# Another order of work inside each step of a hand-scheduled attention kernel

## The chip, the cores and the metric

The kernel runs as one program on one core of a Trainium2 chip. The metric is the device time of one execution in microseconds (us); before and after the change it is compared by medians over runs on the same chip. Engines are named TensorE (PE in the profile, PEld for its weight loads), VectorE (DVE), ScalarE (ACT), GpSimd (POOL) and SyncE (SP, which issues most transfers).

## The reference, cut to what matters

One layer of a transformer on x of 4 batches x 1024 rows x 512 columns: attention with 16 heads of 128, keys and values from a latent of 128 columns, and a mixture of experts behind it. Only the attention is touched.

```python
x_ = layernorm(x)                       # rows of 512
q = rmsnorm(x_ @ wq)                    # 16 heads of 128, rope on the first 64
latent = x_ @ w_kv_down                 # 128 columns
k = rmsnorm(concat(rope(latent @ w_k_rope), latent @ w_k_nope))
p = softmax(causal(q @ k.T / sqrt(128)))
x = x + concat_heads(p @ (latent @ wv)) @ wo
```

Products are made in three passes (hi*hi, hi*lo, lo*hi) of operands that are split into a high and a low part. So each tile that TensorE writes and later multiplies with again is read twice out of PSUM: ScalarE writes the high part, then VectorE subtracts it and writes the low part.

## The kernel before

The attention goes over 4 batches and, within one, over 8 pairs of heads. One pair of one batch is a round; 32 rounds follow each other. A round has 16 steps u: step u stands for query tile 7 - u//2 (128 rows) and head u%2 of the pair, so the score rows shrink from 1024 keys in steps 0 and 1 to 128 in steps 14 and 15. In step u the kernel makes the softmax of u, the scores of u+1, and transposes the probabilities of u-2.

Between these, work of other kinds is laid into fixed steps by tables written by hand (`values_at`, `outs_at`, `project_at`, `turn_qk_at`, `stats_at`, in `attention_bodies`, from L185):

- `values` (4 per round): transposed probabilities of four steps times the latent.
- `out` (8 per round, t = 7 to 0): values times the merged wv*wo, a first and a second half for the two heads. Each half is three matmuls into one bank, and VectorE adds it into the accumulator `at_acc` (L720). Tiles 1 and 0 and the last `values` of a round lie in steps 2 to 5 of the next one.
- `project` (8 per round): queries and keys of the next round for one tile, 15 matmuls. ScalarE then makes four sums of squares (L602), VectorE multiplies the bank by the norm's weights into `at_qk` (L656), which frees the bank, and GpSimd makes the reciprocal root, scales the rows and turns them by the rope tables (L497 to L518).
- `turn_qk` (8 per round): the transposes of one projected tile (L764); ScalarE and VectorE write `at_qkT_hi` and `at_qkT_lo`.
- In a batch's last round also the layer norm of the next batch for eight tiles: `stats` (VectorE, then GpSimd's reciprocal root, L487 and L490), `normal` (VectorE, L694: subtract and multiply), `turn_x` (transposes, L770), `lat` (the product that makes the latent) and `turn_lat` (its transposes).

What sets the order: each engine runs one list of steps, in order and without looking ahead. PSUM has two banks `at_misc` for `values`, `out`, `project` and `lat`, and two banks `at_turn` for all transposes; each kind of bank is used in strict turn, so a use waits until the use before the last has been read by both ScalarE and VectorE (`free_bank`, `free_turn`). A tile of 5 to 8 blocks of probabilities takes two `at_turn` banks, one of up to 4 blocks takes one. `at_slot` has two banks, one for each head's scores.

There are seven bodies of steps: the prologue (layer norm, latent and queries of the first batch), `first_round`, `batch_start` (3 times), `regular` (6 per batch, a loop on the chip, 24 in all), `batch_end` (3 times, the rounds that carry the layer norm), `last_round`, and a tail.

A step of TensorE before is in this order: values, turn_qk, turn_lat, probabilities, turn_x, lat, out, project, scores. VectorE: the row maximum of u, the projection's multiply of the step before, values, turn_qk, turn_lat, probabilities, stats, turn_x, normal, lat, out. ScalarE: turn_qk, turn_lat, probabilities, exponentials, turn_x, lat, project, with exponentials and values ahead of all where the step has values.

Of the kernel before, what the change touches and what calls it, by code (L numbers as in the profile page):

```python
# [15 lines left out]
P = 128  # L16
# [127 lines left out]
class Body:  # L144


    def __init__(self, steps):
        self.steps = steps
        self.misc, self.turns = {}, {}
        for step in steps:  # L150
            for what, n, back in step:
                if what in ("values", "project", "lat"):
                    self.misc[what, n] = len(self.misc)
                if what == "out":
                    for h in range(2):
                        self.misc[what, n, h] = len(self.misc)
                if what in ("turn_qk", "turn_x", "turn_lat"):
                    self.turns[what, n] = len(self.turns)
                if what == "probs":
                    for c in range(len(key_chunks(tile_of(n)))):  # L160
                        self.turns[what, n, c] = len(self.turns)
# [22 lines left out]
def attention_bodies():  # L184
    values_at = {GROUP * n + GROUP + 2: n for n in range(GROUPS)}  # L185
    outs_at = {8: [7], 9: [6], 12: [5], 13: [4], 15: [3, 2], 16 + 4: [1], 16 + 5: [0]}
    project_at = {1: [0], 3: [1], 5: [2], 7: [3], 9: [4], 10: [5], 11: [6], 12: [7]}
    turn_qk_at = {4: [0], 6: [1], 8: [2], 10: [3], 12: [4], 13: [5], 14: [6], 15: [7]}
    stats_at = {0: [0, 1], 1: [2], 2: [3], 3: [4, 5], 4: [6], 5: [7]}
# [3 lines left out]
    def softmax(u, after):  # L193
        step = []
        if u < STEPS and u in values_at:
            step.append(("values", values_at[u], 0))
        if after and u + STEPS in values_at:
            step.append(("values", values_at[u + STEPS], 1))
        return step

    def body(after, heads, fresh, split):
        steps = []
        for u in range(STEPS):
            step = softmax(u, after)
# [40 lines left out]
    for u in range(6):  # L245
        step = softmax(u, True)
        step += [("probs", u - 2 + STEPS, 1)] if u < 2 else []
        tail_steps.append(step + [("out", t, 1) for t in outs_at.get(u + STEPS, [])])
# [5 lines left out]
def attention(nc, x, w_kv_down, q_norm_rows, k_norm_rows, cos, sin, w_hi_dram, w_lo_dram, x2_dram):  # L254
# [4 lines left out]
    with ExitStack() as ctx:  # L259
# [128 lines left out]
        def _(sp):  # L388
# [35 lines left out]
            def step(body, index, r, misc0, turn0, misc_odd, turn_odd, b):  # L424
# [14 lines left out]
                for what, n, back in s:  # L439
# [3 lines left out]
                    if what == "out":  # L443
# [13 lines left out]
                if body is batch_start and index == 6:  # L457
# [8 lines left out]
        def _(pool):  # L466
# [14 lines left out]
            def step(body, index, r, misc0, turn0, misc_odd, turn_odd, b):  # L481
                s = body.steps[index]
                for what, n, back in s:
                    if what == "stats":
# [6 lines left out]
                            .then_inc(ln_rstd_ready, 1)  # L491
                    if what == "project":
# [31 lines left out]
        def _(act):  # L524
# [6 lines left out]
            def step(body, index, r, misc0, turn0, misc_odd, turn_odd, b):  # L531
# [31 lines left out]
                valued = of("values")  # L563
                if valued:
                    exponentials()
                for n, back in valued:
                    act.wait_ge(misc_filled, misc0 + (body.misc["values", n] + 1))
                    high(oT_hi[:, n % 2, :], bank("values", n), oT_hi_done)
# [4 lines left out]
                for n, _ in of("turn_lat"):  # L573
                    turn_is_filled("turn_lat", n)
                    high(lat_raw[:, n * GT:n * GT + 2, :], turn_bank("turn_lat", n)[:, 0:2, :], turn_hi)
# [7 lines left out]
                if not valued:  # L583
                    exponentials()
                for k, _ in of("turn_x"):
                    cols = slice(tile_in(k) * P, (tile_in(k) + 1) * P)
                    turn_is_filled("turn_x", k)
                    high(xT_hi[:, :, cols], turn_bank("turn_x", k), turn_hi)
# [20 lines left out]
        def _(dve):  # L609
# [24 lines left out]
            def step(body, index, r, misc0, turn0, misc_odd, turn_odd, b):  # L634
# [23 lines left out]
                for n, back in of("values"):  # L658
                    groups = (r - back) * GROUPS + n
                    dve.wait_ge(oT_hi_done, groups + 1)  # L660
                    low(oT_lo[:, n % 2, :], bank("values", n), oT_hi[:, n % 2, :], misc_free)
                    mine = slice(GROUP * n, GROUP * n + GROUP)
                    nc.vector.reciprocal(row_inv[:, mine], row_sum[:, mine]).then_inc(inv_ready, 1)
# [4 lines left out]
                for n, _ in of("turn_lat"):  # L668
                    turn_is_high("turn_lat", n)
                    nc.vector.tensor_copy(lat_raw[:, n * GT + 2:n * GT + 4, :], turn_bank("turn_lat", n)[:, 2:4, :]) \  # L670
                        .then_inc(turn_lo, 1)
                for u, _ in of("probs"):
                    t, h = tile_of(u), u % 2
                    at = t % 2 * 2 * P + h * P
                    for c, blocks in enumerate(key_chunks(t)):
# [3 lines left out]
                            pT_hi[:, there, at:at + P], turn_lo)  # L679
                for k, _ in of("stats"):  # L680
# [4 lines left out]
                for k, _ in of("turn_x"):  # L685
                    if body is not prologue:
                        cols = slice(tile_in(k) * P, (tile_in(k) + 1) * P)
                        turn_is_high("turn_x", k)
                        low(xT_lo[:, :, cols], turn_bank("turn_x", k), xT_hi[:, :, cols], turn_lo)
# [1098 lines left out]
```

## Time and profile before

| | |
|---|---|
| median of 3 runs (lowest to highest) | 4060.69 us (4051.83 to 4061.05) |
| the profiled execution's own time | 4065.12 us |
| its span, first to last instruction | 4063.4 us |
| mean granted clock of TensorE | 0.961 |
| busy over the span: PE, PEld, DVE, ACT, POOL | 84%, 68%, 55%, 42%, 46% |

The attention takes about the first 2700 us of the span; what stands behind it is the mixture of experts. PE is the busiest engine in both. Idle time of PE and what ended it are what to look for, since no other engine comes near a full share; in each view the wait is named by the engine and line that waited and by those whose signal came last.

### The profile page before, as it was taken

To read this page: it belongs to the slowest core of one execution; us is meant where nothing else is said; L and a number is where in the kernel's file an instruction comes from. 1 tells how busy PE (TensorE), PEld (TensorE's weight loads), DVE (VectorE), ACT (ScalarE), POOL (GpSimd) and SP (SyncE) were. 2 spreads that over 40 slices of the span, in tenths; PEclk is the share of its full clock that TensorE was granted. 3 is DMA by queue.
4 is the path that set the end of the run, shared out by engine and by line. 5 is a ranking of instruction groups with operands and counts; after the bars stand their busy time and mean duration, and the time that the engine had idled before them with its cause. 6 is when DMAs were issued, how large, how long until landed. Compare 5 with 4: busy or idle time off the path is not lost. (4 is left out here: it accounts for less than half of the span.)

```text
span 4063.4 us, 67370 instructions
## 1 busy us (share of the span) xinstructions
PE 3418.7 (84%) x19108; PEld 2767.8 (68%) x19109; DVE 2238.7 (55%) x3946; ACT 1701.9 (42%) x5019; POOL 1886.1 (46%) x3139
## 2 busy tenths in 40 slices
PE   2588888888888888888888888859995899999997
PEld 1477777677777677777677777747773677677775
DVE  3466666666666666666756666655564334343343
ACT  3354544454444444454444454433331333333332
POOL 1444344334433354344343444403333777777773
PEclk6799999999999999999999999979997999999999
DMA  7201000110000111001120100122222566666664
GB/s 293 79 24 37 23 34 33 50 63 34 25 35 34 44 65 37 34 23 36 45 75 25 36 34 23 36 89 84 62 62 65 151 156 158 154 158 158 152 140 68
DMA packets 97046, 297.84 MB, mean 73 GB/s; under 512 B 14561, under 2 KB 15074, under 8 KB 91554
## 3 DMA queue, kind: packets, MB, share of 16 engines
q1 hardware_dynamic: 52290, 193.28, 13.9%
q0 software_dynamic: 44640, 103.18, 12.2%
q8 instruction: 52, 0.85, 0.1%
q14 instruction: 64, 0.52, 0.0%
HBM read 208.99 MB, written 87.43 MB: 73 GB/s over the span
## 5 line engine op out<-in xcount | busy, mean ns | idle before, releaser
L497 POOL TENSOR_TENSOR at_sums_eps<-at_sums,at_att_eps 128x4 f32<-128x4 f32 x256 | 51.2, 200 | 1259.2 <-ACT at_squares L602 1259.2
L652 DVE TENSOR_REDUCE at_minus_max<-at_slot 128x1 f32<-128x512 f32 (+7 forms) x512 | 386.4, 755 | 393.7 <-PE at_slot L829 393.6
L526 ACT ACTIVATE at_pT_hi<-at_turn 128x384 fp32r<-128x384 f32 (+3 forms) x768 | 364.1, 494 | 423.5 <-PE at_turn L792 423.2
L792 PE MATMUL at_turn<-at_ident,at_probs 128*128 128x128 f32 x2304 | 364.5, 278 | 148.9 <-DVE at_qkT_lo L611 115.8
L559 ACT ACTIVATE at_probs<-at_slot,at_minus_max 128x512 f32<-128x512 f32 (+7 forms) x512 | 383.2, 748 | 174.4 <-DVE at_minus_max L652 171.0
L611 DVE TENSOR_TENSOR at_pT_lo<-at_turn,at_pT_hi 128x384 fp32r<-128x384 f32 (+3 forms) x768 | 408.1, 549 | 61.8 <-ACT at_pT_hi L526 54.7
L602 ACT ACTIVATE at_squares<-at_misc 128x128 f32<-128x128 f32 x1024 | 269.5, 278 | 384.6 <-PE at_misc L45 384.6
L720 DVE SCALAR_TENSOR_TENSOR at_acc<-at_misc,at_row_inv,at_acc 128x512 f32<-128x512 f32 x512 | 382.8, 748 | 39.3 <-PE at_misc L45 13.0
L792 PEld LDWEIGHTS at_turn<-at_ident,at_probs 128*128 128x128 f32 x2304 | 258.1, 141 | 181.6 <-DVE at_qkT_lo L611 131.9
L43 PE MATMUL at_misc<-at_wqk_hi,at_xT_hi 128*128 128x256 f32 x1024 | 312.4, 305 | 65.0 <-DVE at_acc L720 62.9
L511 POOL TENSOR_TENSOR at_turned<-at_qk,at_rope 128x64 f32<-128x64 f32 x1024 | 297.4, 322 | 20.1
L45 PE MATMUL at_misc<-at_wqk_hi,at_xT_lo 128*128 128x256 f32 x1024 | 290.1, 283 | 0.0
L44 PE MATMUL at_misc<-at_wqk_lo,at_xT_hi 128*128 128x256 f32 x1024 | 289.7, 283 | 0.0
L611 DVE TENSOR_TENSOR at_oT_lo<-at_misc,at_oT_hi 128x512 fp32r<-128x512 f32 x128 | 88.6, 692 | 359.7 <-ACT at_oT_hi L526 359.7
L504 POOL TENSOR_TENSOR at_qk<-at_qk,at_rstd 128x512 f32<-128x512 f32 x256 | 266.3, 1040 | 40.4 <-DVE at_qk L656 7.9
L1535 POOL DMA_INDIRECT out<-ex_y,ex_token x160 | 254.4, 1590 | 53.4 <-issue 43.7
L43 PE MATMUL at_slot<-at_qkT_hi 128*128 128x512 f32 (+3 forms) x768 | 273.0, 355 | 4.8 <-ACT at_probs L559 3.4
L43 PE MATMUL ex_gate_up<-ex_w_hi,ex_rowsT_hi 128*128 x640 | 267.6, 418 | 8.4 <-DVE ex_rowsT_lo L1614 2.5
L43 PE MATMUL at_misc<-at_wvo_hi,at_oT_hi 128*128 128x512 f32 x512 | 236.9, 463 | 39.1 <-DVE at_acc L720 24.3
L44 PE MATMUL at_slot<-at_qkT_lo,at_qkT_hi 128*128 128x512 f32 (+3 forms) x768 | 268.5, 350 | 0.0
L500 POOL TENSOR_TENSOR at_rstd<-at_sums_eps,at_minus_half 128x4 f32<-128x4 f32 x256 | 259.1, 1012 | 20.1
L43 PEld LDWEIGHTS at_misc<-at_wqk_hi,at_xT_hi 128*128 128x128 f32 x1024 | 195.6, 191 | 106.0 <-DVE at_acc L720 103.0
(269 smaller groups left out, 9329.3 us busy)
## 6 DMA issues: line engine op xcount, KB each, us to landing
ex_w_raw<-in_w SPq DMA_DIRECT2D x32, 1536.0 KB, 7.6
at_wqk_hi<-scratch_w_hi SPq DMA_DIRECT2D x33, 640.0 KB, 4.1
at_wqk_lo<-scratch_w_lo SPq DMA_DIRECT2D x33, 640.0 KB, 5.2
at_wvo_hi<-scratch_w_hi SPq DMA_DIRECT2D x32, 512.0 KB, 3.6
at_wvo_lo<-scratch_w_lo SPq DMA_DIRECT2D x32, 512.0 KB, 4.5
pw_raw<-in_attn_w SPq DMA_DIRECT2D x8, 1280.0 KB, 7.5
at_x_in<-in_x SPq DMA_DIRECT2D x32, 256.0 KB, 2.7
at_acc<-in_x SPq DMA_DIRECT2D x16, 512.0 KB, 5.0
```

The lines of the kernel that those rows point to most:

```text
L43: pe.matmul(out, a, b, start=start, stop=False)
L44: pe.matmul(out, a, b_rest, start=False, stop=False)
L45: last = pe.matmul(out, a_rest, b, start=False, stop=stop)
L504: nc.gpsimd.tensor_tensor(tile, tile, rstd[:, n, :].unsqueeze(2).to_broadcast([P, 4, DK]), ALU.mult).then_inc(qk_scaled, 1)
L511: nc.gpsimd.tensor_tensor(turned[:, o, 2 * kind:2 * kind + 2], both[:, 2 * kind:2 * kind + 2], rope[:, o, t, kind].unsqueeze(1).to_broadca ...
L526: nc.scalar.activation(dst, src, ACT.Copy).then_inc(signal, 1)
L559: nc.scalar.activation(probs[:, buffer, at:at + width], slot[:, u % 2, 0:width], ACT.Exp, bias=minus_max[:, u % 2:u % 2 + 1], accum_out=ro ...
L602: last = nc.scalar.activation(squares[:, k, :], bank("project", i)[:, k * DK:(k + 1) * DK], ACT.Square, accum_out=sums[:, i, k:k + 1])
L611: nc.vector.tensor_tensor(dst, src, high, ALU.subtract).then_inc(signal, 1)
L652: nc.vector.tensor_reduce(minus_max[:, one], slot[:, u % 2, 0:width], AXIS_X, ALU.max, negate=True).then_inc(max_ready, 1)
L720: nc.vector.scalar_tensor_tensor(out=acc[:, t, :], in0=bank("out", t, h), scalar=row_inv[:, column:column + 1], in1=acc[:, t, :], op0=ALU. ...
L792: last = nc.tensor.transpose(into[:, k - blocks[0], :], probs[:, buffer, at + k * P:at + (k + 1) * P], ident[:])
```

## The change

The same work is done; its order within the steps differs, and one operation changes its engine.

- TensorE's order in a step is now: turn_x, turn_qk, values, out, probabilities, turn_lat, last_turn_x, lat, late_out, project, scores. The head transposes come first; an output tile is written ahead of the probabilities (`out`) or behind them (`late_out`).
- Outputs move to other steps: 7 and 6 both to step 8 (before and behind the probabilities; they were in 8 and 9), 5 and 4 to step 13 (were 12 and 13), 3 and 2 stay in 15 and 1 and 0 are both in step 4 (were 4 and 5). No step now has outputs and a projection, in the regular rounds.
- VectorE and ScalarE follow that order. ScalarE takes the exponentials ahead of the probabilities in steps with values or outputs, and both take the probabilities ahead of the values' split.
- `normal` goes from VectorE (L694) to GpSimd, which takes it behind the `stats` of the same step. The normalised rows are transposed one step later relative to it (first in the step), and `lat` and `turn_lat` move by a step. In the prologue each step carries the statistics of tile k+2, the normalising of k+1 and the transposes of k.
- SyncE's load of the next wvo follows output 0, so it moves a step ahead, as does one load of the accumulator.

```diff
 def attention_bodies():
     values_at = {GROUP * n + GROUP + 2: n for n in range(GROUPS)}
-    outs_at = {8: [7], 9: [6], 12: [5], 13: [4], 15: [3, 2], 16 + 4: [1], 16 + 5: [0]}
+    outs_at = {8: [7], 13: [5], 15: [3], 16 + 4: [1]}
+    late_outs_at = {8: [6], 13: [4], 15: [2], 16 + 4: [0]}
     project_at = {1: [0], 3: [1], 5: [2], 7: [3], 9: [4], 10: [5], 11: [6], 12: [7]}
     turn_qk_at = {4: [0], 6: [1], 8: [2], 10: [3], 12: [4], 13: [5], 14: [6], 15: [7]}
-    stats_at = {0: [0, 1], 1: [2], 2: [3], 3: [4, 5], 4: [6], 5: [7]}
+    stats_at = {0: [0, 1], 1: [2], 2: [3], 3: [4], 4: [5], 5: [6], 6: [7]}
+    turn_x_at = {2: [0], 3: [2], 4: [3], 5: [4], 6: [5], 7: [6], 8: [7]}
+    last_turn_x_at = {2: [1]}
+    lat_at, turn_lat_at = {5: [1], 9: [0]}, {6: [1], 10: [0]}
     late_project_at = {7: [0], 8: [1], 9: [2], 10: [3], 11: [4], 12: [5, 6], 13: [7]}
...
             if fresh:
                 step += [("stats", k, 0) for k in stats_at.get(u, [])]
                 step += [("normal", k, 0) for k in stats_at.get(u - 1, [])]
+                step += [("turn_x", k, 0) for k in turn_x_at.get(u, [])]
             if heads:
                 step += [("turn_qk", i, 0) for i in (late_turn_qk_at if fresh else turn_qk_at).get(u, [])]
-            if fresh:
-                step += [("turn_lat", n, 0) for n in {7: [1], 9: [0]}.get(u, [])]
+            step += values(u, after) + outs(u, after, outs_at)
             if u >= 2:
                 step.append(("probs", u - 2, 0))
             elif after:
                 step.append(("probs", u - 2 + STEPS, 1))
             if fresh:
-                step += [("turn_x", k, 0) for k in stats_at.get(u - 2, [])]
-                step += [("lat", n, 0) for n in {6: [1], 8: [0]}.get(u, [])]
-            step += [("out", t, 0) for t in outs_at.get(u, [])]
-            if after:
-                step += [("out", t, 1) for t in outs_at.get(u + STEPS, [])]
+                step += [("turn_lat", n, 0) for n in turn_lat_at.get(u, [])]
+                step += [("last_turn_x", k, 0) for k in last_turn_x_at.get(u, [])]
+                step += [("lat", n, 0) for n in lat_at.get(u, [])]
+            step += [("late_" + what, t, back) for what, t, back in outs(u, after, late_outs_at)]
...
-    first_steps = [[("stats", 0, 0), ("stats", 1, 0), ("normal", 0, 0), ("turn_x", 0, 0)]]
-    for k in range(1, TB):
-        step = [("stats", k + 1, 0)] if k + 1 < TB else []
-        first_steps.append(step + [("normal", k, 0), ("turn_x", k, 0)])
+    first_steps = [[("stats", 0, 0), ("stats", 1, 0), ("normal", 0, 0)]]
+    for k in range(TB):
+        step = [("stats", k + 2, 0)] if k + 2 < TB else []
+        step += [("normal", k + 1, 0)] if k + 1 < TB else []
+        first_steps.append(step + [("turn_x", k, 0)])
...
+                    if what == "normal":
+                        pool.wait_ge(ln_rstd_ready, b * TB + n + 1)
+                        if n >= 2:
+                            pool.wait_ge(turn_filled, turn0 + (body.turns["turn_x", n - 2] + 1))
+                        nc.gpsimd.tensor_scalar(xn[:, n % 2, :], x_in[:, n % X_STAGES, :], mean_var[:, n, 0:1],
+                                                ln_rstd[:, n:n + 1], ALU.subtract, ALU.mult).then_inc(xn_ready, 1)
...
-                if body is batch_start and index == 6:
+                if body is batch_start and index == 5:
                     load_acc(b, 0)
```

ScalarE's and VectorE's parts of the diff only reorder the same blocks of code: ScalarE now runs turn_x, turn_qk, exponentials (in steps with values or outputs), probabilities, exponentials (in the others), values, turn_lat, last_turn_x, lat, project; VectorE runs row maximum, projection's multiply, turn_x, turn_qk, `add_outputs("out")`, probabilities, values, turn_lat, last_turn_x, stats, lat, `add_outputs("late_out")`.

## Rows read from the trace of the kernel before

**Rows 1.** One regular round: busy us (x instructions) by engine, then clock, DMA share, GB/s.

```profile
core 0: us, PE busy (x) PEld busy (x) DVE busy (x) ACT busy (x) POOL busy (x), PEclk, DMA share, GB/s
1615.42:1692.06 76.64, 67.20 (x422) 56.05 (x422) 47.86 (x80) 37.87 (x132) 32.03 (x72) 1.00 0.08 31
```

**Rows 2.** Waits of TensorE in 500 us of regular rounds, from 1500 to 2000 us.

```profile
PE at_turn L792 <- DVE at_qkT_lo L611: 24.5, 19, 1.4
PE at_misc L43 <- DVE at_acc L720: 22.4, 34, 0.9
PE at_turn L764 <- DVE at_qkT_lo L611: 7.6, 7, 1.2
PE at_turn L792 <- DVE at_pT_lo L611: 5.4, 6, 0.9
```

**Rows 3.** TensorE's timeline: start us, busy us, line, operation, tiles, idle time before.

```profile
1604.48 0.51 PE L43 MATMUL at_misc<-at_pT_hi,at_lat_hi 128*128 128x512 f32 x1 [0.40 <-DVE at_acc L720]
...
1607.03 0.60 PE L764 MATMUL at_turn<-at_ident,at_qk 128*128 128x128 f32 x4
...
1609.27 0.66 PE L764 MATMUL at_turn<-at_ident,at_qk 128*128 128x128 f32 x4 [1.06 <-DVE at_qkT_lo L611]
...
1624.56 1.26 PE L792 MATMUL at_turn<-at_ident,at_probs 128*128 128x128 f32 x8 [0.91 <-DVE at_pT_lo L611]
...
1628.55 0.61 PE L764 MATMUL at_turn<-at_ident,at_qk 128*128 128x128 f32 x4
1629.00 0.60 PE L792 MATMUL at_turn<-at_ident,at_probs 128*128 128x128 f32 x4
1630.96 0.55 PE L792 MATMUL at_turn<-at_ident,at_probs 128*128 128x128 f32 x3 [1.37 <-DVE at_qkT_lo L611]
1631.26 0.48 PE L43 MATMUL at_misc<-at_wvo_hi,at_oT_hi 128*128 128x512 f32 x1
...
1632.75 0.39 PE L43 MATMUL at_slot<-at_qkT_hi 128*128 128x512 f32 x1
...
1637.02 0.39 PE L43 MATMUL at_misc<-at_wqk_hi,at_xT_hi 128*128 128x256 f32 x1 [0.80 <-DVE at_acc L720]
...
1638.92 0.39 PE L43 MATMUL at_slot<-at_qkT_hi 128*128 128x512 f32 x1
```

**Rows 4.** VectorE's groups in one round (1615.42 to 1692.06 us).

```profile
L720 DVE SCALAR_TENSOR_TENSOR at_acc<-at_misc,at_row_inv,at_acc 128x512 f32<-128x512 f32 x16 | 12.0, 748 | 1.0 <-PE at_misc L45 0.2
L656 DVE TENSOR_TENSOR at_qk<-at_misc,at_norm_rows 128x512 f32<-128x512 f32 x8 | 5.5, 686 | 1.0 <-ACT at_squares L602 0.8
L611 DVE TENSOR_TENSOR at_qkT_lo<-at_turn,at_qkT_hi 128x512 fp32r<-128x512 f32 x8 | 5.4, 674 | 0.8 <-ACT at_qkT_hi L526 0.8
```

**Rows 5.** ScalarE's squares in the same round.

```profile
L602 ACT ACTIVATE at_squares<-at_misc 128x128 f32<-128x128 f32 x32 | 8.4, 278 | 11.6 <-PE at_misc L45 11.6
```

**Rows 6.** GpSimd's timeline: one projection's rows, and the start of the next one's.

```profile
1597.76 0.20 POOL L497 TENSOR_TENSOR at_sums_eps<-at_sums,at_att_eps 128x4 f32<-128x4 f32 x1
...
1599.19 1.04 POOL L504 TENSOR_TENSOR at_qk<-at_qk,at_rstd 128x512 f32<-128x512 f32 x1
...
1602.10 0.20 POOL L497 TENSOR_TENSOR at_sums_eps<-at_sums,at_att_eps 128x4 f32<-128x4 f32 x1
```

**Rows 7.** One round's first ten steps, and those of a batch's last round.

```profile
1615.42:1661.95 46.53, 40.40 (x258) 33.95 (x258) 29.63 (x47) 24.62 (x78) 16.05 (x36) 1.00 0.06 23
721.39:785.85 64.46, 50.20 (x280) 40.46 (x280) 44.41 (x80) 27.45 (x71) 14.63 (x34) 0.95 0.13 41
```

**Rows 8.** GpSimd's groups over the whole span.

```profile
L490 POOL TENSOR_TENSOR at_ln_rstd<-at_ln_var,at_minus_half 128x1 f32<-128x1 f32 x32 | 19.4, 607 | 2.5
...
L978 POOL MEMSET ft_router_raw<- 128x512 f32 x1 | 0.5, 524 | 74.2 <-POOLq L259 74.2
```

**Rows 9.** TensorE's timeline in the prologue: two transposes of normalised rows.

```profile
107.80 1.09 PE L770 MATMUL at_turn<-at_ident,at_xn 128*128 128x128 f32 x4 [20.42 <-DVE at_xn L694]
111.55 1.12 PE L770 MATMUL at_turn<-at_ident,at_xn 128*128 128x128 f32 x4 [2.66 <-DVE at_xn L694]
```

**Rows 10.** VectorE's timeline in the prologue: the split between those two.

```profile
109.56 0.69 DVE L611 TENSOR_TENSOR at_xT_lo<-at_turn,at_xT_hi 128x512 fp32r<-128x512 f32 x1 [1.90 <-ACT at_xT_hi L526]
```

More of the change, by code:

```diff
@@ L203, in body @@
         for u in range(STEPS):
-            step = softmax(u, after)
+            step = []
             if fresh:
@@ L244, in attention_bodies @@
     tail_steps = []
-    for u in range(6):
-        step = softmax(u, True)
+    for u in range(5):
+        step = values(u, True) + outs(u, True, outs_at)
         step += [("probs", u - 2 + STEPS, 1)] if u < 2 else []
-        tail_steps.append(step + [("out", t, 1) for t in outs_at.get(u + STEPS, [])])
+        tail_steps.append(step + [("late_" + what, t, back) for what, t, back in outs(u, True, late_outs_at)])
     return (Body(first_steps), body(False, True, False, True), body(True, True, False, True),
@@ L561, in exponentials, with turned_x @@
                                              accum_out=row_sum[:, u:u + 1]).then_inc(exp_done, 1)
[L563 to L568, printed above, removed]
+                def turned_x(kind):
+                    for k, _ in of(kind):
+                        cols = slice(tile_in(k) * P, (tile_in(k) + 1) * P)
+                        turn_is_filled("turn_x", k)
+                        high(xT_hi[:, :, cols], turn_bank("turn_x", k), turn_hi)
+                turned_x("turn_x")
                 for i, _ in of("turn_qk"):
@@ L572, in step @@
                     high(qkT_hi[:, :, cols], turn_bank("turn_qk", i), turn_hi)
-                for n, _ in of("turn_lat"):
-                    turn_is_filled("turn_lat", n)
-                    high(lat_raw[:, n * GT:n * GT + 2, :], turn_bank("turn_lat", n)[:, 0:2, :], turn_hi)
+                late = of("values") + of("out")
+                if late:
+                    exponentials()
                 for u, _ in of("probs"):
@@ L657, in step, with turned_x, add_outputs @@
                                             norm_rows[:], ALU.mult).then_inc(misc_free, 1)
[L658 to L663, printed above, removed]
+                def turned_x(kind):
+                    for k, _ in of(kind):
+                        cols = slice(tile_in(k) * P, (tile_in(k) + 1) * P)
+                        turn_is_high("turn_x", k)
+                        low(xT_lo[:, :, cols], turn_bank("turn_x", k), xT_hi[:, :, cols], turn_lo)
+                def add_outputs(kind):
+                    for t, back in of(kind):
+                        if back == 0 and body in (first_round, batch_start) or back == 1 and body is regular:
+                            dve.wait_ge(acc_loaded[t // 2], 16 * (b + 1))
+                        dve.wait_ge(inv_ready, (r - back) * GROUPS + ((TB - 1 - t) // 2 + 1))
+                        for h in range(2):
+                            column = 2 * (TB - 1 - t) + h
+                            dve.wait_ge(misc_filled, misc0 + (body.misc["out", t, h] + 1))
+                            if h:
+                                dve.wait_ge(misc_free, misc0 + body.misc["out", t, h])
+                            nc.vector.scalar_tensor_tensor(out=acc[:, t, :], in0=bank("out", t, h),
+                                                           scalar=row_inv[:, column:column + 1], in1=acc[:, t, :],
+                                                           op0=ALU.mult, op1=ALU.add).then_inc(misc_free, 1)
+                turned_x("turn_x")
                 for i, _ in of("turn_qk"):
@@ L794, in step @@
                             last.then_inc(turn_filled, 1)
-                    if what == "out":
+                    if what in ("out", "late_out"):
                         g = n // 2
```

80 lines of the change are left out of this document (33 added, 47 removed).

## The prediction, made before the changed kernel was run

> **What bounds the kernel now.** I read the table of engines first: TensorE is busy 84% of the span, and no other engine over 55%. Then I took one regular round out of the attention, from the first probability transposes of one round to those of the next. It lasts 76.64 us, at a granted clock of 1.00 and 67.2 us of PE busy [rows 1]; there are 24 such rounds and 8 of other kinds. So the question is what PE waits for. The view of waits over 500 us of such rounds gives 59.9 us in four lines, all on VectorE: 24.5 us for probability transposes behind the split of a head transpose (`at_qkT_lo`), 22.4 us for a bank that the accumulation (`at_acc`) has not freed, 7.6 us for a head transpose behind the one before it, 5.4 us for probabilities behind the ones before [rows 2]. That is 9.2 us per round. Walking the whole round on PE's timeline, and counting also the slow start of each matmul group behind a wait and the gaps too short to be listed, I get 11.9 us: 64.7 us is what PE's own queue needs. The shape of each loss is visible in the timeline [rows 3]: a head transpose at 1628.55, the first four probability blocks at 1629.00, and then nothing until 1630.96, since the second bank of `at_turn` still holds the head transpose, whose high and low part take until then. VectorE itself is busy 47.9 of 76.64 us [rows 1]: it is late, not full. The bound is the order, and this change is all order.
>
> **The regular round, place by place.** I laid the new order out by hand for each engine, with the durations of the rows: a pair of output halves 1.49 us (1631.26 to 1632.75), a head transpose 0.45, a projection 1.90 (1637.02 to 1638.92) [rows 3]; on VectorE an accumulation 0.75 (0.8 start to start), the projection's multiply 0.69, a split of 512 columns 0.67 [rows 4]; four squares on ScalarE about 1.15 us [rows 5]. The letters are used below.
>
> (a) Steps 2 and 3. Before, ScalarE and VectorE split the values ahead of the probabilities, and the next probabilities waited 0.91 us for it [rows 3], 1.2 with the slow start. Now the probabilities go ahead: high part 0.6, low part 0.65 behind the exponentials, some 0.5 us late instead. Gain 0.7.
>
> (b) Steps 4 and 5. Before 1.5 us at the head transpose (idle 1.37) and 1.0 at the projection behind output 0 (idle 0.80) [rows 3]. Now output 1 (1.49 us) stands between the head transpose and the probabilities, which covers the 1.9 us of the split with the four blocks. But its second half needs the bank of projection 1, whose squares and multiply end 0.55 us too late. Output 0 then follows its accumulations without a gap, and the scores, not a projection, follow it. Gain 1.9.
>
> (c) Step 6. The same 1.5 us at the second head transpose. Now the values (five us) stand behind it. Gain 1.5.
>
> (d) Steps 8 and 9. Before 1.4 and 0.7. Now the second half of output 7 waits 0.3 for projection 3's multiply, output 6 some 0.1 to 0.2 for output 7. Four accumulations now follow each other, 3.2 us, so VectorE ends step 8 about 1 us behind TensorE; step 9 has no output, and takes that back. Gain 1.6.
>
> (e) Steps 12 to 15. Before 4.4 us: outputs 5 and 4 at their banks (2.2 with the projection and values behind them; the 0.40 in the rows is one), the head transpose of step 15 behind the values' split (1.06 idle), output 2 behind output 3 [rows 2, 3]. Now: output 5's second half stands 0.8 + 0.8 us behind projection 7, while squares and multiply need 0.3 + 1.15 + 0.69 = 2.1: 0.6 lost. Output 4 follows its accumulation: 0.5 lost. In step 15 output 3 needs the split of values 2, which ended only 1.0 us earlier, and the split now comes behind the probabilities' (0.4 + 0.5 + 0.7 us and 0.5 of signals and fill): 1.1 lost, a stall that the old order did not have. 0.1 more at output 2. Gain 4.4 - 2.3 = 2.1, and 0.2 in steps 10 and 11.
>
> Sum: 0.7 + 1.9 + 1.5 + 1.6 + 2.3 = 8.0 us of 76.64, which leaves a round of 68.6. Low end of the term: only (c) and half of the rest, 4.7. High end: all but the 0.6 and 1.1 that no order of mine avoids, 10.2.
>
> **The other bodies.** `batch_start` (3) is a regular round in all these places: 8.0 each. `first_round` has no outputs in step 4 to put in the cover, and no values in step 2: (c), (d), (e), 5.4. `last_round` and tail have no head transposes: 1. For `batch_end` (3) the first ten steps take 64.46 us, against 46.53 in a regular round [rows 7]. The old order loses there behind VectorE's statistics and normalising. The new one takes the normalising from VectorE but makes a loop: transposes of tile k, split, probabilities' split, statistics of the next tile, GpSimd's reciprocal root, normalising, transposes of the next tile, now first in TensorE's queue, so that nothing runs ahead of it. Laid out by hand PE stands there for 2.8, 2.7, 3.4, 2.2, 0.6 and 3.7 us in steps 2 to 7. The rest saves about as much, so I take +2 each, from -5 to +8. The SyncE queue: wvo's load, a step earlier, stands behind the x loads, which now wait for GpSimd's fifth tile; it has three steps of slack.
>
> **Normalising on GpSimd.** No row has this operation there. The nearest are the scaling of 128x512 by a broadcast, two inputs, 1.04 us [rows 6], and a memset of that size, 0.52 [rows 8]. I take 1.04, being nearer in kind; VectorE took half. In the Trainium skill, "GPSIMD Engine Reference" (3.1) has about 0.77 us for a tight one-input loop over 512 elements; by it the prologue term below would be 2 us smaller.
>
> **The prologue** loses. Its transposes of x are 3.75 us apart [rows 9]: transposes, high part, low part (start 1.76 us behind the transposes [rows 10]), statistics. Now the next tile's normalising stands on GpSimd behind the statistics of the tile after it: 1.76 + 0.6 for the low part + 0.9 statistics + 0.1 + 0.4 + 0.6 for the root [rows 8] + 1.04 + 0.05 = 5.45. Six times 1.7, 1.3 at the first, less 2.1 since the last two follow closely: 9.4 us lost.
>
> **Sum.** 27 x 8.0 + 5.4 + 1 + 3 x 2 - 9.4 = 219 us. From the profiled execution's 4065.1 that is 3846; its time stands 4.4 us over the median of the runs, so 3842, and I say 3840.
>
> **Rivals.** First, *half the cover fails*. VectorE's queue in steps 4, 8, 13 and 15 is longer than TensorE's. If its lateness (1 us in each of four places by my layout) isn't taken back but delays the row maximum, the exponentials and the scores, 4 us per round go: 27 x 4 = 108, so 3950. For it: `at_acc` is already the second wait [rows 2]. Against: VectorE would be busy 48 of 68.6 us, 70%.
>
> Second, *GpSimd becomes the bound of steps 12 to 15*. A projection holds it 4.34 us (1597.76 to 1602.10, back to back) [rows 6]; three in a row end 13.0 us behind the squares of the first, and my layout needs the last head transpose 13.1 us behind them. Margin 0.1. If the chain is 2 us later than that, 27 x 2 = 54 is lost: 3895.
>
> Third, *the waits only change their names*: the head transpose, moved first, waits for what it waited for before, and each bank too. Then 4060. Against: (c) has five us of matmuls to put in the place of a wait.
>
> Fourth, on the other side: *head transposes first block the queue*. In steps 6, 10 and 14 they stood behind 5.3, 3.9 and 2.5 us of values, which covered a late GpSimd; now the values stand behind them. A projection of 7.0 us on GpSimd instead of 4.34 eats three times 2.66 us, all 8.0 of the gain; at 7.5 us the round is 1.5 longer than before, and the kernel takes 27 x 1.5 more, 4100. Against: TensorE hardly waited for GpSimd at all [rows 2].
>
> Fifth, *the ports*: GpSimd's normalisings lie blocked while VectorE makes statistics (0.7 us each). 32 times that is 22 us, if all of it is on the path: 3862. The Trainium skill, "Perfetto Trace Analysis" (Optimizing Scalar/DVE Operations), warns that work moved from VectorE to GpSimd may gain nothing since they share a port. The old trace cannot show it for this operation.
>
> **How the numbers follow.** My forecast 0.60 (its own range 3800 to 3885), half the cover 0.22, GpSimd the bound 0.05, ports 0.04, names only 0.04, blocked queue 0.05. A measurement of this kernel tells about 0.3% from no change. Faster by more than that: the first four, 0.91; within: 0.03; slower: 0.06. The range that leaves out two in ten runs from 3790 (the gain per round 9.9) to 3960.
>
> **What would show each step.** A regular round of 68.6 us; no PE wait on `at_qkT_lo` at L792 in steps 6 and 8; a new PE wait on `at_oT_lo` of about 1 us in step 15 and on `at_qk` in steps 4, 8 and 13; waits on `at_acc` under 1.2 us per round; prologue transposes 5.4 us apart; in `batch_end` PE waiting on GpSimd's `at_xn`, some 15 us in each. I am wrong if the round stays above 72 us, most likely by row maxima that start long after their scores, or if PE waits on `at_qk` of L518.

## The result, and the profile after

The changed kernel takes 3905.11 us (median of 4 runs, 3900.78 to 3908.27) against 4060.87 us before (median of 4 runs): a ratio of 0.9617, 95% interval 0.9596 to 0.9639. It is 3.8% faster. Forecast were 3840 us and a gain of 5.4%. The wide range of 3790 to 3960 holds the time; the forecast's own range, 3800 to 3885, misses it by 20 us. Rows and rounds of the changed kernel are read from one profiled execution, which took 3907.04 us.

The regular round came out as laid out by hand. The window from one round's first probability transposes to the next one's, as in [rows 1]:

```profile
core 0: us, PE busy (x) PEld busy (x) DVE busy (x) ACT busy (x) POOL busy (x), PEclk, DMA share, GB/s
1542.05:1610.71 68.66, 66.28 (x422) 55.82 (x422) 47.37 (x80) 38.30 (x132) 32.08 (x72) 1.00 0.10 34
```

68.66 us against 76.64, with the same 422 matmuls and the same work on the other engines. Forecast was 68.6. TensorE's waits in 380 us of such rounds (1500 to 1880), which answer to [rows 2]:

```profile
PE at_misc L43 <- DVE at_qk L674: 6.7, 17, 0.5
PE at_misc L43 <- DVE at_oT_lo L629: 4.7, 5, 0.9
PE at_turn L805 <- DVE at_pT_lo L629: 1.2, 5, 0.2
```

These are all that the view lists: 12.6 us in 380, 2.3 per round, where 9.2 stood. TensorE's idle time falls from 9.4 to 2.4 us per round, and its busy time from 67.2 to 66.3, most likely the slow starts behind waits that are gone. Both waits that led the old list are gone: `at_qkT_lo`, and, in these rounds, `at_acc`. In their place stand mainly the two that the layout named: the projection's multiply ahead of an output's second half (three times per round), and the values' split ahead of output 3. On TensorE's timeline, which answers to [rows 3] (in order: steps 3, 4, 6, 6, 6, 13, 15):

```profile
1550.51 1.25 PE L805 MATMUL at_turn<-at_ident,at_probs 128*128 128x128 f32 x8 [0.24 <-DVE at_pT_lo L629]
...
1556.33 0.50 PE L43 MATMUL at_misc<-at_wvo_hi,at_oT_hi 128*128 128x512 f32 x1 [0.51 <-DVE at_qk L674]
...
1564.04 0.61 PE L777 MATMUL at_turn<-at_ident,at_qk 128*128 128x128 f32 x4
1564.40 0.48 PE L43 MATMUL at_misc<-at_pT_hi,at_lat_hi 128*128 128x512 f32 x1
...
1569.74 0.82 PE L805 MATMUL at_turn<-at_ident,at_probs 128*128 128x128 f32 x6
...
1597.50 0.50 PE L43 MATMUL at_misc<-at_wvo_hi,at_oT_hi 128*128 128x512 f32 x1 [0.46 <-DVE at_qk L674]
...
1605.82 0.49 PE L43 MATMUL at_misc<-at_wvo_hi,at_oT_hi 128*128 128x512 f32 x1 [0.94 <-DVE at_oT_lo L629]
```

In step 6 the values (1564.40) fill the time in which the head transpose is split, and all six blocks of probabilities follow without a gap.

The last head transpose of a round stands right behind GpSimd. Its last write for that tile, and the transpose:

```profile
1603.78 0.32 POOL L532 TENSOR_TENSOR at_qk<-at_turned 128x64 f32<-128x64 f32 x1
```

```profile
1604.26 0.62 PE L777 MATMUL at_turn<-at_ident,at_qk 128*128 128x128 f32 x4
```

GpSimd ends at 1604.10, and TensorE starts 0.16 us later, without an idle time that the view lists. Nothing is lost, and nothing is to spare.

So where did 63 us of the forecast go? Nearly all of it to the parts that carry the layer norm. The table gives, from the traces, the start of the mask matmul of the first scores of all, the time from that matmul in one round to that in the next, and the median of the runs:

| kernel | first scores at | regular round | the three `batch_end` rounds | median us |
|---|---|---|---|---|
| before | 186.96 | 76.65 | 101.45, 101.23, 102.89 | 4060.87 |
| changed | 205.63 | 68.64 | 118.18, 115.90, 117.45 | 3905.11 |
| e1_vector_normal | 184.78 | 68.66 | 98.85, 101.76, 98.42 | 3836.26 |
| e2_normal_first | 185.74 | 68.67 | 99.11, 93.48, 94.99 | 3824.25 |
| e3_before_pool | 201.84 | 76.64 | 104.79, 103.55, 103.46 | 4086.72 |
| e4_values_split_14 | 201.80 | 68.18 | 117.21, 116.76, 115.30 | 3894.14 |
| e5_heads_behind | 203.54 | 70.64 | 117.89, 118.60, 118.69 | 3964.66 |
| e6_outputs_behind | 201.84 | 73.15 | 120.65, 119.76, 120.58 | 4037.82 |
| e7_outputs_14 | 183.27 | 72.1 to 73.0 | 97.03, 95.44, 98.35 | 3935.15 |
| e8_project_2 | 186.42 | 71.7 to 72.2 | 96.92, 95.40, 95.45 | 3939.58 |
| e9_together | 185.49 | 67.76 | 94.49, 95.98, 92.85 | 3800.83 |
| e10_projections_earlier | 186.56 | 67.61 | 94.40, 99.26, 93.40 | 3798.09 |

From the two executions' spans (4063.4 and 3905.3), the difference of 158.1 us is: first scores 18.7 later; three `batch_end` rounds 46.0 longer; the other 28 of the first 31 rounds 220.6 shorter (7.9 each); the last round's scores 2.3 longer; 4.4 less behind them. The first of these, the later first scores, begins in GpSimd's timeline of the prologue:

```profile
109.65 2.09 POOL L504 TENSOR_SCALAR at_xn<-at_x_in,at_mean_var,at_ln_rstd 128x512 f32<-128x512 f32 x1
115.23 0.19 POOL L495 TENSOR_TENSOR at_ln_var<-at_mean_var,at_ln_eps 128x1 f32<-128x1 f32 x1 [3.49 <-DVE at_mean_var L724]
115.50 0.56 POOL L498 TENSOR_TENSOR at_ln_rstd<-at_ln_var,at_minus_half 128x1 f32<-128x1 f32 x1
116.05 2.08 POOL L504 TENSOR_SCALAR at_xn<-at_x_in,at_mean_var,at_ln_rstd 128x512 f32<-128x512 f32 x1
```

and in TensorE's, as [rows 9]:

```profile
111.89 1.09 PE L783 MATMUL at_turn<-at_ident,at_xn 128*128 128x128 f32 x4 [22.91 <-POOL at_xn L504]
118.19 1.11 PE L783 MATMUL at_turn<-at_ident,at_xn 128*128 128x128 f32 x4 [5.21 <-POOL at_xn L504]
```

The normalising takes 2.08 us on GpSimd, twice what I took for it. And it waits: the second normalising could start at 111.7, when the first had ended and its own reciprocal root (109.10 + 0.56) was long made, but it stands in GpSimd's list behind the next tile's root, which waits until 115.23 for statistics. So the first two transposes are 6.30 us apart, where they were 3.75.

### The profile page after: what moved, and what is told of

Read it like the earlier page. It is cut to its first block and busy times, and to the rows that moved or that the text cites. A ratio compares the mean times of both kernels' runs of the same rounds, so it can differ in the third digit from the quotient of the medians.

```text
span 3905.3 us, 67370 instructions
## 1 busy us (share of the span) xinstructions
PE 3414.8 (87%) x19108; PEld 2780.3 (71%) x19109; DVE 2212.6 (57%) x3914; ACT 1714.9 (44%) x5019; POOL 1950.4 (50%) x3171
## 5 line engine op out<-in xcount | busy, mean ns | idle before, releaser
L540 ACT ACTIVATE at_pT_hi<-at_turn 128x384 fp32r<-128x384 f32 (+3 forms) x768 | 356.2, 491 | 692.9 <-PE at_turn L805 692.5
L43 PE MATMUL at_misc<-at_wvo_hi,at_oT_hi 128*128 128x512 f32 x512 | 247.8, 484 | 70.4 <-DVE at_qk L674 39.2
L805 PEld LDWEIGHTS at_turn<-at_ident,at_probs 128*128 128x128 f32 x2304 | 271.4, 144 | 51.1 <-DVE at_pT_lo L629 14.4
L45 PE MATMUL at_slot<-at_qkT_hi,at_qkT_lo 128*128 128x512 f32 (+3 forms) x768 | 266.2, 347 | 0.0
L43 PE MATMUL at_misc<-at_pT_hi,at_lat_hi 128*128 128x512 f32 (+1 forms) x640 | 250.4, 391 | 2.7 <-DVE at_pT_lo L629 2.7
```

What stands on the lines that cost most here:

```text
L43: pe.matmul(out, a, b, start=start, stop=False)
L45: last = pe.matmul(out, a_rest, b, start=False, stop=stop)
L540: nc.scalar.activation(dst, src, ACT.Copy).then_inc(signal, 1)
L805: last = nc.tensor.transpose(into[:, k - blocks[0], :], probs[:, buffer, at + k * P:at + (k + 1) * P], ident[:])
```

## The experiments

Each run was timed against the kernel before on the same chip; ratios are of those pairs. The kernel before took 4060.37 to 4066.20 us as the median of these groups, so a difference of a few us between kernels of different groups says nothing by itself; the rounds in the table then say more. Where lines of a view of waits are shown below, smaller ones and, where said, those of a `batch_end` round are left out.

### Where the layer norm loses: its length or its place

**e1_vector_normal**: the normalising returns to VectorE.

```diff
-                    if what == "normal":                      # gpsimd
-                        ... nc.gpsimd.tensor_scalar(xn[...], ...)
+                for k, _ in of("normal"):                     # vector, behind the statistics
+                    ... nc.vector.tensor_scalar(xn[...], ...)
```

> The changed kernel with the normalising back on VectorE, behind the statistics of the step; all else new. The changed kernel's rounds with the layer norm last about 116 to 118 us and its prologue transposes stand 6.32 us apart, with 2.08 us of GpSimd in each. Theory A (the length of the operation on GpSimd is the loss): about 1.5 us less per tile, prologue 4.8 us apart, 12 us less per such round, some 45 us in all, so 3860 us. Theory B (its place is the loss: first in TensorE's queue behind a chain through the next tile's statistics): the chain stays, only shorter, and this run gains less than the one that changes the place alone. Theory C (neither; the rounds lose by the later statistics and latent): no more than 10 us gained.

Measured: 3836.26 us, ratio 0.9434 (0.9418 to 0.9449). It is 69 us faster than the changed kernel. Prologue transposes stand 3.8 us apart (2.98 for the last), and the three rounds are together 52.5 us shorter than the changed kernel's. The total is more than theory A's 45 us, and the spacing is the old kernel's, not the 4.8 us of theory A. This run changes the place too, which my expectation missed: on VectorE the normalising no longer stands behind GpSimd's root of the next tile. So it can't part length from place; the next run does.

**e2_normal_first**: GpSimd normalises, but ahead of the step's reciprocal root.

```diff
-                step += [("stats", k, 0) for k in stats_at.get(u, [])]
                 step += [("normal", k, 0) for k in stats_at.get(u - 1, [])]
+                step += [("stats", k, 0) for k in stats_at.get(u, [])]
...
-        step = [("stats", k + 2, 0)] if k + 2 < TB else []
-        step += [("normal", k + 1, 0)] if k + 1 < TB else []
+        step = [("normal", k + 1, 0)] if k + 1 < TB else []
+        step += [("stats", k + 2, 0)] if k + 2 < TB else []
```

> The changed kernel with GpSimd still normalising, but ahead of the same step's reciprocal root instead of behind it. Theory A: nothing gained, since the operation stays 2.08 us long. Theory B: the chain now goes over two tiles, so the prologue's period falls to 3.2 to 3.8 us (18 to 22 us less), and the three rounds with the layer norm fall to 95 to 101 us (15 to 20 less each): 65 to 80 us in all, about 3835 us. Theory C: under 10 us.

Measured: 3824.25 us, ratio 0.9408 (0.9392 to 0.9424). The median is 81 us under the changed kernel's. Its trace, first the prologue:

```profile
117.04 1.12 PE L783 MATMUL at_turn<-at_ident,at_xn 128*128 128x128 f32 x4 [3.32 <-POOL at_xn L504]
120.02 1.11 PE L783 MATMUL at_turn<-at_ident,at_xn 128*128 128x128 f32 x4 [1.86 <-POOL at_xn L504]
```

then the normalising itself (shortest, median and longest in ns):

```profile
L504 POOL TENSOR_SCALAR at_xn<-at_x_in,at_mean_var,at_ln_rstd x32: 2072/2079/2094, 108.4 to 1865.1; 128x512 f32<-128x512 f32 x32
```

The operation is as long as ever, and the time is back: behind the first two spaces (1.97 and 4.44 us) the transposes stand 3.0 to 3.5 us apart, and the three rounds are 64 us shorter in sum. Theory A falls, theory B stands. With the place right, the slower engine is even the better one for this: 12 us faster than e1, on the same chip, with every run of e2 (to 3827.04) under every run of e1 (from 3829.28). In the traces the 12 us lie in the three rounds: there TensorE waits 7.0 us in sum for `at_xn` from GpSimd, and 16.8 us in e1 for `at_xn` from VectorE. That this comes of the 0.54 us per tile which VectorE is spared is likely, not shown.

**e3_before_pool**: the kernel before, with GpSimd normalising and nothing else.

```diff
-                for k, _ in of("normal"): ...                 # vector
+                    if what == "normal": ...                  # gpsimd, behind the statistics' root
```

> The kernel before with one part alone: GpSimd normalises. Theory A: 2.08 against 0.54 us for 32 tiles, 25 to 50 us slower than before. Theory B: the prologue has the same chain as the changed kernel's, 6.3 us apart, 18 us lost; in the three rounds the transposes of x stand behind the probabilities, which cover some, 2 to 6 us lost each: 25 to 35 us slower. If instead it takes load off VectorE and the rounds get shorter by it, it is within 10 us of before.

Measured: 4086.72 us, ratio 1.0053 (1.0036 to 1.0069), 20.5 us slower. The prologue has the chain of the changed kernel, 6.32 us apart:

```profile
115.24 1.12 PE L770 MATMUL at_turn<-at_ident,at_xn 128*128 128x128 f32 x4 [5.21 <-POOL at_xn L496]
121.56 1.12 PE L770 MATMUL at_turn<-at_ident,at_xn 128*128 128x128 f32 x4 [5.21 <-POOL at_xn L496]
```

The three rounds lose 2.1 us each in the mean, not 15: in the old order the transposes of x stand behind the probabilities, later in the step, and wait only 2 to 3 us per round for the rows. So in those rounds it takes both halves of the change, normalising behind the root and transposes first, to make the loss. The total of 20.5 us lies under the ranges of both theories (25 to 50, 25 to 35). What bears theory B out is the trace: the chain of 6.3 us, and 2.1 us per round where B had 2 to 6.

### What each part of the regular round's order is worth

**e5_heads_behind**: head transposes behind the values again.

```diff
+            step += values(u, after)
             if heads:
                 step += [("turn_qk", i, 0) for i in ...]
-            step += values(u, after) + outs(u, after, outs_at)
+            step += outs(u, after, outs_at)
```

> The changed kernel with one part undone: in steps 6, 10 and 14 TensorE's head transposes stand behind the values again. Mine: the second bank of transposes in step 6 waits for the head transpose's split again, 1.5 us per round, 27 rounds, 40 us slower than the changed kernel's 3905, with the wait of probability transposes on at_qkT_lo back at once per round. Rival: the exponentials of those steps, which ScalarE takes behind the head transposes, start behind the values as well and hold up scores, 3 us per round or more. Other rival: the outputs' order did all of it, nothing changes.

Measured: 3964.66 us, ratio 0.9764 (0.9744 to 0.9783), 60 us slower than the changed kernel; the round is 70.64 us, 2.0 longer (40 us and 1.5 were expected). Waits over 500 us (1500 to 2000), which hold six regular rounds; those of the `batch_end` round behind them, and the 7.4 us on `at_qk`, are left out:

```profile
PE at_turn L806 <- DVE at_qkT_lo L630: 6.5, 6, 1.1
PE at_turn L778 <- DVE at_qkT_lo L630: 5.0, 6, 0.8
PE at_misc L43 <- DVE at_oT_lo L630: 3.2, 6, 0.5
```

The wait in step 6 is back (1.1 us idle), and a second one that I had not counted, a head transpose behind the one before it (0.8), as in the old step 15; the wait at output 3 gets 0.4 shorter in exchange. No score waited in the regular rounds: the exponentials' rival did not show.

**e6_outputs_behind**: outputs in their old steps, all behind the probabilities.

```diff
-    outs_at = {8: [7], 13: [5], 15: [3], 16 + 4: [1]}
-    late_outs_at = {8: [6], 13: [4], 15: [2], 16 + 4: [0]}
+    outs_at = {}
+    late_outs_at = {8: [7], 9: [6], 12: [5], 13: [4], 15: [3, 2], 16 + 4: [1], 16 + 5: [0]}
...
-    for u in range(5):                     # steps of the tail
+    for u in range(6):
```

> The changed kernel with the outputs back in their old steps and all behind the probabilities (8, 9, 12, 13, 15, 15, 4, 5); head transposes stay first. Mine: the cover in steps 4 and 8 goes, and projections stand behind outputs again: 1.9 us per round in steps 4 and 5, 1.6 in 8 and 9, 1.0 in 12 to 15, 4.5 in all, a round of 73.1 us, 27 x 4.5 = 121 us slower than the changed kernel, 4026. Rival: the head transposes' place alone carries the gain, and the round stays under 70 us.

Measured: 4037.82 us, ratio 0.9944 (0.9924 to 0.9964), and a round of 73.15 us, where 73.1 was forecast. In the same 500 us, the two largest:

```profile
PE at_turn L805 <- DVE at_qkT_lo L629: 16.7, 13, 1.4
PE at_misc L43 <- DVE at_acc L692: 14.8, 25, 0.8
```

Both old waits return. Of the 8.0 us per round, the outputs' places carry 4.5 and the head transposes' 2.0, each measured with the other in force. No run undoes what is left of it, the probabilities' split ahead of the values' in steps 2 and 3 among it.

**e4_values_split_14**: ScalarE and VectorE split the values ahead of the probabilities in step 14.

```diff
+                split_values([v for v in of("values") if v[0] == 2])
                 for u, _ in of("probs"):
...
-                for n, back in of("values"): ...
+                split_values([v for v in of("values") if not (v[0] == 2)])
```

> The changed kernel, with the values' split ahead of the probabilities' again in step 14 alone. Mine: output 3 in step 15 stops waiting for it (0.94 us idle now), 0.8 us per round, 27 rounds, 22 us faster than the changed kernel. Rival: the later split of the probabilities holds up the transposes or the outputs by as much, and the time stays within 5 us.

Measured: 3894.14 us, ratio 0.9583 (0.9567 to 0.9599), 11 us under the changed kernel; the two intervals touch, so the gain rests on the round, which is 68.18 us, 0.46 shorter (12 us over 27 rounds). Half of what I expected: the wait at output 3 only shrinks.

```profile
1593.77 0.49 PE L43 MATMUL at_misc<-at_wvo_hi,at_oT_hi 128*128 128x512 f32 x1 [0.43 <-DVE at_oT_lo L632]
```

The chain from the last values matmul through high part (0.60 us) and low part (0.69) is longer than the probabilities, scores and head transpose in front of output 3, even with nothing else in it.

### How near the next limit is

**e7_outputs_14** is e2 with outputs 5 and 4 a step later; **e8_project_2** is e7 with projection 1 a step earlier.

```diff
-    outs_at = {8: [7], 13: [5], 15: [3], 16 + 4: [1]}
-    late_outs_at = {8: [6], 13: [4], 15: [2], 16 + 4: [0]}
+    outs_at = {8: [7], 14: [5], 15: [3], 16 + 4: [1]}
+    late_outs_at = {8: [6], 14: [4], 15: [2], 16 + 4: [0]}
...
-            step += values(u, after) + outs(u, after, outs_at)
+            step += outs(u, after, outs_at) + values(u, after)
...
-    project_at = {1: [0], 3: [1],
+    project_at = {1: [0], 2: [1],          # e8 only
```

> The kernel with GpSimd's normalising ahead (3824 us) with outputs 5 and 4 in step 14 instead of 13, output 5 between the head transposes and the values. Mine: projection 7's multiply is then long done (0.46 us idle in step 13 goes), and output 3 in step 15 has output 4 and the scores between itself and the values (0.94 us idle goes); some slow starts with them; 1.6 us per round over 28 rounds, 45 us, 3780. Rival: six accumulations in steps 14 and 15 follow each other on VectorE (0.8 us each), and the waits come back under at_acc at outputs 4, 3 and 2: within 10 us of 3824.

> The run before with projection 1 in step 2 instead of 3 as well. Mine: its multiply no longer holds the second half of output 1 in step 4 (0.51 us idle and a slow start), 0.6 us per round in 24 to 27 rounds, 15 us faster than the run before it. Rival: step 2 has values and eight blocks of probabilities too, and squares and multiply there delay the row maxima and exponentials of 1024 keys, so that scores wait: 0 to 20 us slower than the run before it.

Measured: e7 3935.15 us, ratio 0.9693 (0.9677 to 0.9710), where 3780 was expected; it is 111 us slower than e2. e8 3939.58 us (5 runs), ratio 0.9702 (0.9686 to 0.9719), which is not told apart from e7. What sank e7 is a wait that neither the expectation nor its rival named, the first of these. Waits over 300 us (1500 to 1800), the largest three:

```profile
PE at_turn L777 <- POOL at_qk L532: 11.4, 4, 2.8
PE at_misc L43 <- DVE at_oT_lo L629: 4.0, 4, 1.0
PE at_misc L43 <- DVE at_acc L692: 3.2, 6, 0.7
```

and GpSimd beside it, with the transpose that waited:

```profile
1732.84 0.20 POOL L511 TENSOR_TENSOR at_sums_eps<-at_sums,at_att_eps 128x4 f32<-128x4 f32 x1 [2.72 <-ACT at_squares L620]
...
1737.20 0.20 POOL L511 TENSOR_TENSOR at_sums_eps<-at_sums,at_att_eps 128x4 f32<-128x4 f32 x1
...
1741.27 0.32 POOL L532 TENSOR_TENSOR at_qk<-at_turned 128x64 f32<-128x64 f32 x1
```

```profile
1741.72 0.65 PE L777 MATMUL at_turn<-at_ident,at_qk 128*128 128x128 f32 x4 [2.85 <-POOL at_qk L532]
```

The two outputs in step 13 were what gave GpSimd time for projection 6. Without them TensorE comes to the head transpose of step 14 2.85 us before GpSimd has ended at 4.36 us per projection, and the round rises to 72.1 to 73.0 us. Of the rest of the rise, which is 3.5 us or more, waits on `at_acc` at outputs are a part (0.8 us), as the rival had it; the wait on `at_oT_lo`, which was to go, is still 1.0 us. That is the second rival of the prediction, in a kernel that pulls step 14 ahead. In e8 most rounds of the profiled execution are 71.7 us, 0.4 under e7's shortest, and that execution took 3920 us, the 15 us less that were expected; but the other four runs took 3939 to 3943, no better than e7's. All that is on record of those is a lower mean granted clock of TensorE, 0.944 to 0.948 against 0.955; why it is lower stays open, and so does what the move is worth beside e7.

**e9_together** takes e2, the step-14 split of e4, and projection 1 in step 2, with outputs 5 and 4 left in step 13.

> What the runs so far point to, together: the changed kernel with GpSimd's normalising ahead, the values' split of step 14 ahead of the probabilities', and projection 1 in step 2. A round of 68.65 less 0.46 less 0.45 is 67.7 us; over 27 rounds 25 us less than 3824, so about 3800 us. Rival: GpSimd, which has only 0.1 us to spare behind the last head transpose of a round, takes back what step 14 gains: 3812 us.

Measured: 3800.83 us, ratio 0.9355 (0.9342 to 0.9368). The round is 67.76 us, where 67.7 was expected. The estimate of 3800 held.

**e10_projections_earlier** is e9 with projections spread differently.

```diff
-    project_at = {1: [0], 2: [1], 5: [2], 7: [3], 9: [4], 10: [5], 11: [6], 12: [7]}
+    project_at = {1: [0], 2: [1], 5: [2], 6: [3], 7: [4], 9: [5], 11: [6], 12: [7]}
```

> The run before with projections 3 to 6 in steps 6, 7, 9 and 11 instead of 7, 9, 10 and 11, which spreads GpSimd's rows: then only two projections stand back to back. Mine: nothing waits for GpSimd in the run before, so nothing is gained there, and step 10 loses the projection that covered the values' split and the row maxima: 0 to 15 us slower. Rival: steps 12 to 15 are held by GpSimd after all, and the round falls by up to 1 us, 25 us faster.

Measured: 3798.09 us, ratio 0.9349 (0.9336 to 0.9361): the interval overlaps e9's, so the two are not told apart. The round is 0.15 us shorter. The last head transpose now starts 1.5 us behind GpSimd's last write for it, where it is 0.14 in e9; that this gave no more shows that GpSimd did not hold e9's rounds by more than 0.15 us. e9 and e10 beat both the kernel before and the changed one.

## Why the prediction was right, and where it was not

**The bound and the regular round: right.** TensorE's own queue waited on late splits and banks, and the order alone changed that. The term of 8.0 us per round measures 8.0 (76.65 to 68.64). The places agree in what could be seen: new idle times of 0.51, 0.46 and 0.94 us where 0.55, 0.6 and 1.1 were named (b, e), 0.23 for 0.3 in (d), 0.24 for some 0.5 in (a), nothing in (c). The 0.5 us at output 4 in (e) doesn't show at all. The split of the 8.0 by (a) to (e) was not measured place by place; e6 confirms the sum of the outputs' share, e5 gave 2.0 where (c) alone has 1.5, so a part booked under (e) belongs to the head transposes. The layout is borne out; that its sum is right to 0.1 us is partly luck, since places are off by up to 0.5 us and cancel.

**The rivals.** *Half the cover fails* did not happen: VectorE's four accumulations in a step were taken back, and no score or maximum shows in TensorE's waits. *GpSimd becomes the bound* did not happen in the changed kernel, but it was as near as my layout had it, with a margin of 0.1 us: the last head transpose starts 0.13 to 0.16 us behind GpSimd's last write in all 24 regular rounds, the same distance as in e7 where it waits for it. e7 shows what one step less costs. *Waits only change their names*: no. *Head transposes block the queue*: not in the regular rounds, where no wait on GpSimd's rope shows in 380 us; only in `batch_end`, where the first such round has one of 2.8 us, against 1.1 before. *The ports*: the normalising lasts 2.07 to 2.10 us in all 32 places of the changed kernel. That alone is no test, since there it never meets the statistics in time. It does in e2: eight of its 32 normalisings overlap them, others run beside accumulations and splits for their whole length, and all last 2.07 to 2.09 us, as beside an idle VectorE. The statistics take 0.66 to 0.69 us there, and 0.66 to 0.70 before the change. So nothing blocks either measurably, and the warning of the Trainium skill, "Perfetto Trace Analysis" (Optimizing Scalar/DVE Operations), did not decide here.

**The step that failed is the layer norm's.** Two terms were mis-sized. The three `batch_end` rounds were to gain 2 us each, from -5 to +8, and lost 15.3 each: 52 us. The prologue was to lose 9.4 and lost 18.7, of which 1.8 lie ahead of its first statistics and have nothing to do with the change. Together they are 61 of the 63 us between 3842 and 3905. The wide range holds the result by luck: its upper end was set for lost cover in the regular rounds, which did not happen, and a layer norm that goes wrong by 61 us was in no rival. What was wrong in the two terms:

First, the price. I bounded an operation that no row showed by a two-input multiply (1.04 us) and a memset (0.52), and took the higher as if it were an upper end. It was 2.08. In the prologue this is most of the error: six spaces grew by 2.5 us where 1.7 stood, and the first transpose came 2.3 us later behind the statistics where 1.3 stood. The last space shrank by 0.9 and not by 2.1, since it was only 2.98 us long before; I had taken all seven for 3.75. No run shortens the operation alone, so what 1.04 us would have given stays an estimate. The figure of about 0.77 us in the Trainium skill, "GPSIMD Engine Reference" (3.1), for a tight loop of one input over 512 elements, was further off.

Second, the saving in `batch_end`. I had the chain's parts right but believed that what the old order lost would pay for it. TensorE's waits on `at_xn` in the first such round (687.68 to 805.86):

```profile
PE at_turn L783 <- POOL at_xn L504: 17.6, 5, 4.1
```

Forecast were 15.4, so this is off by 2.2. Against them I booked about 17 us saved elsewhere. But TensorE was idle for only 19.4 us in the whole of that round before (101.45 less 82.06), and 9.5 of these are still there beside the 17.6: 9.9 were saved, 7.5 too few. With the 9.0 us of the third point that makes up this round's error: it was to be 2 us shorter and was 16.7 longer, 18.7 us off.

Third, the clock, at 9.0 us the largest of the three and in no term of the sum. The same matmuls became longer. One such round, before and changed, and the third such round of e9, which never left the full clock:

```profile
721.32:822.77 101.45, 82.06 (x485) 67.32 (x484) 65.91 (x118) 44.52 (x144) 38.59 (x88) 0.97 0.15 47
```

```profile
687.68:805.86 118.18, 91.07 (x486) 75.96 (x485) 62.57 (x110) 44.52 (x144) 54.51 (x96) 0.84 0.12 41
```

```profile
1804.59:1897.44 92.85, 77.94 (x485) 64.59 (x485) 61.75 (x110) 44.24 (x144) 54.56 (x96) 1.00 0.16 52
```

TensorE is 9.0 us longer busy in it than before, with as many instructions. The granted clock fell from 0.97 to 0.84, that is, part of the round ran at the lower of its two levels, and busy time goes with it: 77.9 us at 1.00 (e9), 85.6 at 0.90 (e2's first such round), 91.1 at 0.84. Over the three rounds 23.3 of the 46.0 us are busy time. That the five stalls of 2.2 to 4.1 us in each of these rounds brought the clock down is an inference. For it: the twelve such rounds of the four kernels with the chain behind the root and transposes first (changed, e4, e5, e6) have 0.84 to 0.89, the 24 of the other eight 0.90 to 1.00. Against its being all: e2's first such round and e10's second have 0.90 with one wait of 2.0 us on `at_xn`. No run changed the clock alone.

## What to carry to other kernels

An order of work can be costed: lay the new lists out engine by engine with the durations of the trace, and write down each place where a bank or a split isn't ready; here it gave the round to 0.1 us, with single places off by up to 0.5. The danger lies at the rare bodies, which one treats in a sentence: 3 of 32 rounds and the prologue took back 65 us. A saving that is booked there has a ceiling that the old trace shows, the idle time of that body. When an operation moves to another engine, look at what stands ahead of it in that engine's list before its length: GpSimd's four times longer operation is 12 us faster than VectorE's ahead of the next tile's root, and 69 us slower behind it.

## What the hardware showed unexpectedly

A subtract-and-multiply of 128x512 by two per-row scalars takes 2.08 us on GpSimd, twice its multiply of a tile of that shape by a broadcast one (1.04 us), and 0.54 us on VectorE; on GpSimd it is as long beside a busy VectorE as beside an idle one. And stalls of a few us seem to cost more than themselves: in the changed kernel's rounds with five of them TensorE's granted clock was 0.84 to 0.87 in the mean, and as much time went into slower matmuls as into the added idling.
